# The first chunk of each y stage gathered early, and its late rows added by one-hot matmuls and masks

**Profile.** The page is one execution under the profiler, slowest core; times in us unless marked ns, Lnnn a source line. Parts: engine busy times, 40 slices in busy tenths (PEclk is TensorE's granted clock), DMA queues, the critical chain, the costliest instruction groups (busy, mean ns, idle before and its releaser), DMA issues.

```text
span 1285.4 us, 11550 instructions
## 1 busy us (share of the span) xinstructions
PE 536.1 (42%) x2417; PEld 397.0 (31%) x2417; DVE 747.9 (58%) x1714; ACT 312.4 (24%) x594; POOL 935.9 (73%) x991
## 2 busy tenths in 40 slices
PE   1476555555655555223222212233330567445500
PEld 1243332333333332222222212222220557444500
DVE  6665444545545467798888987767764354332320
ACT  0143222222222322321222222222222222111100
POOL 6777777777777773677777766777777777777775
PEclk9997776677777786665665656666665555555555
DMA  1200111111111110221222212221211000000000
GB/s 27 53 14 14 20 20 20 20 20 20 20 20 20 20 21 26 82 86 53 89 88 89 89 57 73 75 73 48 70 45 44 13 12 11 11 11 11 11 11 8
DMA packets 44727, 48.81 MB, mean 38 GB/s; under 512 B 21402, under 2 KB 41378, under 8 KB 44706
## 3 DMA queue, kind: packets, MB, share of 16 engines
q0 software_dynamic: 31392, 15.74, 7.3%
q1 hardware_dynamic: 13154, 32.76, 7.0%
q10 hardware_dynamic: 160, 0.10, 0.0%
HBM read 26.41 MB, written 22.52 MB: 38 GB/s over the span
## 4 chain that ended last, share of the span: by engine, by line
POOL 59%; issue 24%; DVE 8%; PE 5%; DMA 2%; ACT 1%; POOLq 0%; DVEq 0%; ACTq 0%
POOL x_ring L506 26%; POOL y_ring L506 20%; POOL out_dram L579 12%; PE bank L805 2%; DVE bank L1308 2%; DMA y_ring<-y_by_slot,si_ring 1%; PE bank L775 1%; DVE sc_out L1249 1%; PE bank L795 1%; DVE sc_in L1344 0%; PE bank L676 0%; DVE st L1316 0%; DVE j_parts L1332 0%; DVE cz L1331 0%; DVE rd L1410 0%
## 5 line engine op out<-in xcount | busy, mean ns | idle before, releaser
L506 POOL DMA_INDIRECT y_ring<-y_by_slot,si_ring x392 | 369.9, 944 | 152.2 <-issue 149.1
L579 POOL DMA_INDIRECT out_dram<-o_ring,di_ring x196 | 192.6, 983 | 61.4 <-issue 60.5
L506 POOL DMA_INDIRECT x_ring<-in_x_dram,di_ring x196 | 185.4, 946 | 60.6 <-issue 60.6
L506 POOL DMA_INDIRECT x_ring<-in_x_dram,si_ring x196 | 185.5, 947 | 59.7 <-issue 59.4
L1236 DVE SCALAR_TENSOR_TENSOR hits<-bank,src,place 128x197 f32<-128x197 f32 x196 | 75.1, 421 | 207.6 <-PE bank L628 204.2
L759 PE MATMUL bank<-ident,x1d 128*128 128x128 f32 x196 | 43.7, 379 | 265.8 <-DVE x1d L1319 265.8
L759 PEld LDWEIGHTS bank<-ident,x1d 128*128 128x128 f32 x196 | 35.0, 201 | 269.1 <-issue 253.3
L805 PE MATMUL bank<-wf,ZT 128*128 128x32 f32 x392 | 87.9, 392 | 27.4 <-ACT ZT L1064 27.4
L805 PEld LDWEIGHTS bank<-wf,ZT 128*128 128x128 f32 x392 | 88.1, 332 | 32.9 <-ACT ZT L1064 32.9
L648 PE MATMUL bank<-ident,x_ring 128*128 128x128 f32 x98 | 26.3, 411 | 127.6 <-DMA x_ring<-in_x_dram,si_ring 120.1
L775 PEld LDWEIGHTS bank<-wd,x1T 128*128 128x128 f32 x392 | 77.3, 273 | 3.7
(11 more groups left out here) (273 smaller groups left out, 1274.6 us busy)
## 6 DMA issues: line engine op xcount, KB each, us to landing
xin<-in_x_dram SPq DMA_DIRECT2D x13, 960.0 KB
out_dram<-od SPq DMA_DIRECT2D x13, 960.0 KB
y_ring<-y_by_slot,si_ring POOLq DMA_INDIRECT x392, 2.4
y_by_slot<-T SPq DMA_DIRECT2D x26, 224.0 KB, 2.0
x_ring<-in_x_dram,di_ring POOLq DMA_INDIRECT x196, 2.4
x_ring<-in_x_dram,si_ring POOLq DMA_INDIRECT x196, 2.4
out_dram<-o_ring,di_ring POOLq DMA_INDIRECT x196, 2.1
brow<-in_L_gnn_b_dram SPq DMA_DIRECT2D x1, 192.0 KB
```

The costliest lines, as they stand in the source:

```text
L506: nc.gpsimd.indirect_dma_start(out=ring, out_offset=None, in_=table, in_offset=bass.IndirectOffsetOnAxis(ap=idx[:, s, k:k + 1], axis=0)).t ...
L579: nc.gpsimd.indirect_dma_start(out=out[:, :], out_offset=bass.IndirectOffsetOnAxis(ap=di_ring[:, s, k:k + 1], axis=0), in_=o_ring[:, s, k, ...
```

**Old kernel.**

| | before |
|---|---|
| median of 3 runs (lowest to highest) | 1284.92 us (1284.63 to 1285.05) |
| profiled execution | 1287.22 us, its span 1285.4 us |
| POOL busy | 935.9 us (73%), 991 instructions |
| DVE busy | 747.9 us (58%), 1714 instructions |
| PE busy | 536.1 us (42%), 2417 matmuls |
| ACT busy | 312.4 us (24%), 594 instructions |
| chain that ended last | POOL 59%, issue 24%, DVE 8%, PE 5%, DMA 2% |

**Task.**

```python
x1 = layernorm(x + segment_mean(mlp(x[dst], x[src] - x[dst]), dst))
w_hat = -dinv[dst] * edge_weight * dinv[src]
prop = lambda v: segment_sum(w_hat[:, None] * v[src], dst)
Tx1 = prop(x1)                       # first y stage
Tx2 = 2.0 * prop(Tx1) - x1           # second y stage
out = layernorm(x1 + relu(x1 @ W[0] + Tx1 @ W[1] + Tx2 @ W[2] + b))
```

**Patch.** The first chunk of a y stage is gathered from a second table (`e1_dram`, `e2_dram`) in which the last chunk's rows and the joint row are zero. What it lacks is added later: for each of its 14 slot columns a one-hot matmul brings the 15 late rows (14 slots and the joint row) of every partition to the partition that wants them, VectorE multiplies by a mask `late_at` and reduces over the 15. The dense block that ran beside the first gather, and the order of the dense blocks behind it, are moved by one pair of chunks.

```diff
@@ GpSimd
+            def y_early(table):
+                for k in range(C):
+                    nc.gpsimd.indirect_dma_start(
+                        out=o_ring[:, 0, k, :], out_offset=None, in_=table[:, :],
+                        in_offset=bass.IndirectOffsetOnAxis(ap=early_i[:, k:k + 1], axis=0)).then_inc(s_ge, 16)
...
+            pool.wait_ge(s_e1, 16 * LAST)
+            y_early(e1_dram)
             for v in range(2):
                 pool.wait_ge(s_gx[0][v], LOOPS * (64 * PAIRS[v]))
...
             pool.wait_ge(s_y1, 16 * (LAST + NE + 1))
-            with pool.Fori(0, LOOPS - 1) as i:
-                y_chunk(i * 2, 0, 0, y1_dram)
-                y_chunk(i * 2 + 1, 1, 0, y1_dram)
-            y_chunk(LAST - 1, 0, 0, y1_dram)
-            y_chunk(LAST, 1, 0, y1_dram, pieces=True)
+            y_chunk(1, 1, 0, y1_dram, 0)
+            y_chunk(2, 0, 0, y1_dram, 0)
+            with pool.Fori(1, LOOPS - 1) as i:
+                y_chunk(i * 2 + 1, 1, 0, y1_dram, i * 2)
+                y_chunk(i * 2 + 2, 0, 0, y1_dram, i * 2 + 1)
+            y_chunk(LAST, 1, 0, y1_dram, LAST - 1, pieces=True)
+            pool.wait_ge(s_e2, 16 * LAST)
...
+            y_early(e2_dram)
@@ TensorE
+            def late(stage):
+                for k in range(C):
+                    if k > 3 or stage:
+                        pe.wait_ge(v_late, stage * C + k - 3)
+                    pe.matmul(late_ps[k % 4], whereT[:, k * P:(k + 1) * P], late_rows, start=True,
+                              stop=True).then_inc(t_late, 1)
+                pe.wait_ge(v_late, stage * C + C)
...
+            pe.wait_ge(v_j1, 1)
+            late(0)
...
-            with pe.Fori(0, B_BOTH + 1) as k:
+            with pe.Fori(0, B_BOTH) as k:
                 dense(k, BANKS, P, k * 4)
             carry(2)
-            with pe.Fori(B_BOTH + 1, NK) as k:
+            pe.wait_ge(v_j2, 1)
...
+            late(1)
+            with pe.Fori(B_BOTH, NK) as k:
                 dense(k, BANKS, P, k * 4)
@@ VectorE
+            def add_late(at, stage):
+                for k in range(C):
+                    dve.wait_ge(t_late, (stage - 1) * C + k + 1)
+                    dve.tensor_tensor(picked, late_ps[k % 4].rearrange("p (l f) -> p l f", f=D),
+                                      late_at[:, k, :].rearrange("p (l o) -> p l o", o=1).broadcast_to([P, NL, D]),
+                                      ALU.mult).then_inc(v_late, 1)
+                    dve.wait_ge(v_late, (stage - 1) * C + k + 1)
+                    at.link(dve.tensor_reduce(added_ps[:, k, :], picked.rearrange("p l f -> p f l"), AX, ALU.add))
+
+            def weigh_first(at, stage):
+                dve.wait_ge(s_ge, stage * (16 * C))
...
+                at.link(dve.tensor_tensor(o_ring[:, 0, :, :], o_ring[:, 0, :, :], added_ps, ALU.add))
+                dve.tensor_tensor(sc_in[:, :, 1:C + 1], o_ring[:, 0, :, :].rearrange("p t f -> p f t"),
+                                  spread(w_ps[:, 0:C], C), ALU.mult).then_inc(v_y, 1)
+                scan(at, 0, stage)
...
@@ VectorE, first y stage (both(i) now weighs the chunks 2i + 2 and 2i + 3)
             at = Steps(base)
+            add_late(at, 1)
+            weigh_first(at, 1)
+            weigh(at, 1, 1, 0, 1)
             dense_between(at, 0)
...
-            with dve.Fori(0, B_BOTH) as i:
+            with dve.Fori(0, B_BOTH - 1) as i:
                 at = Steps(i * K_B + base)
                 both(at, i, i + 1, 1)
...
-            weigh(at, 2 * LOOPS - 2, 0, LOOPS - 1, 1, ahead=False)
-            dense_squares_2(B_BOTH)
-            dense_out(at, B_BOTH)
+            weigh(at, LAST - 1, 0, LOOPS - 2, 1, ahead=False)
+            dense_squares_1(B_BOTH)
+            dense_squares_2(B_BOTH - 1)
+            dense_x1(at, B_BOTH)
+            dense_out(at, B_BOTH - 1)
             weigh_end_1(at)
             weigh_end_2(at)
@@ VectorE, second y stage
-            dense_between(at, B_BOTH + 1)
+            dve.wait_ge(v_j2, 1)
+            add_late(at, 2)
+            weigh_first(at, 2)
+            weigh(at, 1, 1, 0, 2)
+            dense_sum(at, B_BOTH, B_BOTH * 4)
+            dense_centre(at, B_BOTH + 1)
+            dense_squares_1(B_BOTH + 1)
+            dense_squares_2(B_BOTH)
+            dense_x1(at, B_BOTH + 1)
+            dense_out(at, B_BOTH)
+            dense_sum(at, B_BOTH + 1, (B_BOTH + 1) * 4)
+            dense_centre(at, B_BOTH + 2)
...
             both(at, C_BOTH - 1, NK - 1, 2, more=False)
-            weigh(at, 2 * C_BOTH, 0, C_BOTH, 2)
             dense_squares_1(NK, TAILP, TAILR)
             dense_squares_2(NK - 1)
             dense_x1(at, NK, TAILP, TAILR)
             dense_out(at, NK - 1)
-            weigh(at, 2 * C_BOTH + 1, 1, C_BOTH, 2)
             dense_sum(at, NK, NK * 4, TAILP, TAILR, [1])
```

More of the change, by code:

```diff
@@ L59, in build @@
     LAST2 = C - 2 * ENDS[-1]
+    NL = C + 1
+    NG = -(-C // 4)
     R = 60
@@ L120, in build @@
         S = sb("S", [P, T, D])
-        T1 = sb("T1", [P, T, D])
+        T1 = sb("T1", [P, TJ, D])
+        early_i = sb("early_i", [P, C], I32)
+        place_0 = sb("place_0", [P, C])
+        late_at = sb("late_at", [P, C, NL])
         x_ring = sb("x_ring", [P, 2, C, 2 * D])
@@ L173, in build @@
         j_sq = sb("j_sq", [P, D])
-        j_y1 = sb("j_y1", [P, D])
-        j_y2 = sb("j_y2", [P, D])
         j_s2 = sb("j_s2", [P, D])
@@ L201, in build, with two_end_tiles @@
         mk_end = end_tiles(sqf[:, :, :])
-        in_end = end_tiles(o_ring[:, :, :, :].rearrange("p a n f -> p (a n) f"))
-        out_end = end_tiles(y_ring[:, :, :, :].rearrange("p a n f -> p (a n) f"))
+        cz_flat = cz[:, :, :].rearrange("p n f -> p (n f)")
+        E2 = D * (2 * ENDS[-1] + 1)
+        def two_end_tiles(flat, third):
+            at = [0, D * (2 * ENDS[0] + 1), D * (2 * (ENDS[0] + ENDS[1]) + 2)]
+            return [flat[:, at[j]:at[j + 1]].rearrange("p (f t) -> p f t", f=D) for j in range(2)] + [
+                third.rearrange("p (f t) -> p f t", f=D)]
+        in_end = two_end_tiles(sc_in[:, :, :].rearrange("p f t -> p (f t)"), cz_flat[:, 0:E2])
+        out_end = two_end_tiles(y_ring[:, 0, :, :].rearrange("p n f -> p (n f)"), cz_flat[:, E2:2 * E2])
+        where = x1d[:, :, :].rearrange("p r f -> p (r f)")[:, 0:C * P].rearrange("p (k q) -> p k q", q=P)
+        whereT_kept = S[:, T - C * P // D:T, :].rearrange("p t f -> p (t f)")
+        whereT = x_ring[:, :, :, :].rearrange("p a n f -> p (a n f)")[:, 0:C * P]
+        late_rows = T1[:, T - C:TJ, :].rearrange("p t f -> p (t f)")
+        picked = mk[:, :, :].rearrange("p f t -> p (f t)")[:, 0:NL * D].rearrange("p (l f) -> p l f", f=D)
+        j_y1 = j_y2 = T1[:, T, :]
         out_2 = mk[:, :, :].rearrange("p f t -> p (f t)")[:, 0:3 * D].rearrange("p (f t) -> p f t", f=D)
@@ L224, in build @@
         nd2_ps = bank[5][:, T:2 * T]
+        late_ps = [bank[i][:, 0:NL * D] for i in range(4)]
+        added_ps = bank[6][:, 0:C * D].rearrange("p (t f) -> p t f", f=D)
+        where_ps = [bank[2], bank[3]]
         st_ps = bank[7][:, 0:4 * R].rearrange("p (k r) -> p k r", r=R)
@@ L234, in build @@
         y1_dram = nc.dram_tensor("y1_by_slot", [P * TJ + P, D], F32, kind="Internal").ap()
+        e1_dram = nc.dram_tensor("y1_early", [P * TJ + P, D], F32, kind="Internal").ap()
+        e2_dram = nc.dram_tensor("y2_early", [P * TJ + P, D], F32, kind="Internal").ap()
         y2_dram = nc.dram_tensor("y2_by_slot", [P * TJ + P, D], F32, kind="Internal").ap()
@@ L245, in build @@
         s_gyend = sem("s_gyend")
+        s_ge = sem("s_ge")
+        s_e1 = sem("s_e1")
+        s_e2 = sem("s_e2")
+        v_where = sem("v_where")
+        t_where = sem("t_where")
+        a_where = sem("a_where")
+        a_whereT = sem("a_whereT")
+        t_late = sem("t_late")
+        v_late = sem("v_late")
         v_ends = sem("v_ends")
@@ L356, in build @@
         y1_st = y1_dram[0:P * TJ, :].rearrange("(p t) f -> p t f", p=P)
+        e1_st = e1_dram[0:P * TJ, :].rearrange("(p t) f -> p t f", p=P)
+        e2_st = e2_dram[0:P * TJ, :].rearrange("(p t) f -> p t f", p=P)
         y2_st = y2_dram[0:P * TJ, :].rearrange("(p t) f -> p t f", p=P)
@@ L432, in _ @@
             sp.dma_start(y2_dram[P * TJ:P * TJ + P, :], zeros[:, 0:D]).then_inc(s_zero, 16)
+            sp.dma_start(e1_dram[P * TJ:P * TJ + P, :], zeros[:, 0:D]).then_inc(s_zero, 16)
+            sp.dma_start(e2_dram[P * TJ:P * TJ + P, :], zeros[:, 0:D]).then_inc(s_zero, 16)
+            none = zeros[:, 0:D].rearrange("p (o f) -> p o f", o=1).broadcast_to([P, NL, D])
+            sp.dma_start(e1_st[:, T - C:TJ, :], none).then_inc(s_zero, 16)
+            sp.dma_start(e2_st[:, T - C:TJ, :], none).then_inc(s_zero, 16)
             with sp.Fori(0, LAST) as c:
                 need(sp, v_y1, c + 1)
+                sp.dma_start(e1_st[:, bass.ds(c * C, C), :], T1[:, bass.ds(c * C, C), :]).then_inc(s_e1, 16)
```

(184 more changed lines are left out.)

**Outcome.** New time over old: 1.0104, so slower.

The kernel became slower: 1299.17 us (median of 6 runs, 1296.53 to 1301.07) against 1284.99 us for the kernel before, run beside it; the ratio is 1.0104, 95% interval 1.0087 to 1.0120. The profiled execution took 1299.71 us, its span is 1297.9 us.

A forecast was written before the change was run, and what follows sets the result against it. GpSimd's indirect DMAs were taken to pace nearly the whole program. Its 27 us gain would be lost waiting for VectorE: gathers end at 1021 us, no earlier, and the first output chunk comes 13 us late, giving 1297 us (1285 to 1307).

The forecast's parts named there:

- The gaps are worth about 27 us to GpSimd: Before each y stage's first gather: filling idle gaps of 21.65 and 8.34 us gains GpSimd alone about 17.5 + 9 = 27 us.
- Adding takes 1.7 us a column and 24 us a stage: VectorE in each y stage: multiplying and reducing 480 elements for each of 14 columns takes 1.7 us each, 24 us together.
- Nothing of the adding is absorbed in stage one, which ends at about 771 us: First y stage: VectorE hardly waits, so all 24 us of adding count; the stage ends about 771 us, against 773 before.
- In stage two VectorE reaches the third chunk at about 845 us, and GpSimd stops from 827 to 846: Second y stage: moved sum and dense block hold VectorE until about 845 us; GpSimd's two-slot ring stops it 827 to 846.
- The last dense block delays the scatter to 1035 us: After chunk 11 of stage two: a full dense block and store make the first output chunk ready about 1035, 13 us late.
- The early gathers of the second stage overhang by some 8 us: Before stage two: one chunk's early gathers, 17.5 us, exceed the 8.34 us gap by some 8 us.
- The strongest way to the other side: Stage two: if VectorE reaches chunk 2 20 us earlier, GpSimd hardly stalls, about 1278 us; faster by over 0.2% got 0.15.

**Why the prediction was right.**

The prediction was 1297 us (1285 to 1307), slower; 1299.17 was measured.

The main cause: at two points VectorE comes too late for GpSimd. The change fills GpSimd's two gaps, but gives VectorE 47.6 us of adding and, in the second y stage, puts a whole dense block ahead of the third chunk (chunk 2) and another one behind the twelfth (chunk 11). GpSimd, whose ring holds two chunks, then stops 21.7 us in that stage and 11.4 us ahead of the scatter, each time for VectorE: more than the early gathers bring. With VectorE's dense work ahead of the third chunk cut to 4 of 60 rows the first stop fell to 1.4 us and the kernel to 1278.83 us; with that behind chunk 11 cut so, the second fell to 3.3 us and the kernel to 1289.72 us.

- **The gaps are worth about 27 us to GpSimd.** Right. With the new order and no adding, the kernel took 1314.05 us when the first chunk was gathered after the whole table and 1285.3 us when it was gathered early: 28.8 us.
- **Adding takes 1.7 us a column and 24 us a stage.** Right: 1.70 and 23.8 us. The estimate came from a like product and a like reduction of 448 elements, 0.62 and 0.93 us; on 480 they took 0.66 and 0.97. The reduction reads across a stride of 32 elements and is the dearer of the two; a reduction of 448 elements along rows took 0.61 us in the kernel before. The Trainium skill, SBUF — State Buffer, section on the DMA port swizzle, says that SBUF has 16-byte lines and that an access which crosses to a new one pays a penalty. The trace agrees, with 0.93 against 0.61 us; but the two reductions also differ in their results (32 and 14 of them), and no run varied the stride alone.
- **Nothing of the adding is absorbed in stage one, which ends at about 771 us.** The time was right, the words were not. The dense block was to last until about 576 us and did until 576.4; the stage's joint row was written at 769.0 us, 3.9 us earlier than before. But without the adding that row was written only 12.2 us earlier, not 23.8: about half of the adding fills time in which VectorE would have waited 13.7 us for the second chunk's rows. The prediction added up VectorE's work step by step, and its sum did not use these words, so the number did not suffer. It did not name the 7.4 us that GpSimd now stops in this stage; GpSimd was through with the stage's gathers at 754.7 us all the same, and the stage's last row waited for VectorE.
- **In stage two VectorE reaches the third chunk at about 845 us, and GpSimd stops from 827 to 846.** Right: 845.4, and the stop lasted from 825.5 to 847.2 us. Between its weighings of the second and the third chunk VectorE was not always busy: of 46 us it waited 10.6 us for TensorE's matmuls of the dense blocks and 1.9 us for ScalarE. Cutting VectorE's own instructions alone was enough to remove 20.3 us of the stop.
- **The last dense block delays the scatter to 1035 us.** Right: it began at 1034.6 us. In the trace of the change VectorE waits 3.4 us there for ScalarE, which waits for the store of that block.
- **The early gathers of the second stage overhang by some 8 us.** Mis-sized: they ended at 772.2 us, 3.2 us after VectorE had written the stage's last row at 769.0 us, because in stage one GpSimd finished at 754.7 us, 10.7 us earlier than before, and so began them sooner. It did not matter: VectorE was at its adding until 794.9 us, long after these rows had come.
- **The strongest way to the other side, 1278 us if VectorE came to the third chunk 20 us earlier.** Taking most of VectorE's dense work away there made just that happen: 20.3 us of stop less and 1278.83 us.

What the order alone costs could be read before only as a part of the sum. Measured: with the order moved, the first chunk gathered late and no adding, 1314.05 us against 1286.78 us beside it. With the early gathers as well, 1285.3 us; with the adding as well, 1299.17 us. Taken in this sequence the three parts are about +27 us for the order, −29 for the early gathers, and +14 for the adding. The kernel before took 1284.99 us beside the change and 1286.78 us beside the other two, so the last part is good to about 2 us; no run keeps the early gathers and the adding in the old order. The 14 us is far less than the 47.6 us that the adding takes: without it VectorE waits 13.7 us in stage one, and 8.8 and 15.8 us in stage two, for chunks that GpSimd has yet to bring.

The 26 further stores are not the cause: with each of them made twice the kernel took 1295.91 us, not more than the change.

**What to carry to other kernels.**

The idle time of the pacing engine can be filled only if its partner has room as well: add up the partner's whole work between two points that both must pass, and look at where its waits lie, before moving work there. A ring of two buffers lets the producer run ahead by two chunks at most (here 35 us), less what it has fetched already: when VectorE began its 46 us without a consumed chunk, at 799 us, GpSimd had 26 us of gathers left before it stopped. What the stretch has beyond that is a stop of the producer, and here the stop came out at the end in full (20.3 us less stop, 20.3 us less time). The same dense work cost some 27 us more here when a whole block of it lay ahead of one chunk and another behind the twelfth, so work that may be done at any time is better kept between the chunks than collected in one stretch. A third order of the blocks was not run.

**What the runs showed of the hardware.**

A GpSimd gather kept its 0.94 us (in the median) and 0.30 us of issue in every run, also beside 52 more stores of 224 KB than before. The Trainium skill, Perfetto Trace Analysis, section on the DMA instruction of GpSimd, says that such a row ends when the descriptors are written and not when the data has moved; the trace agrees, with 0.94 us for the row and 2.4 us from issue to landing. So the pace of the gathers could not be seen to depend on the stores. The stores themselves took longer to land: the median of those into the full table went from 2.0 us before to 2.5 us with 26 more stores and to 2.8 us with 52 more.

In the middle of each y stage GpSimd stood still once for some 2 us with nothing in the profile that it waited for (in stage one 1.97 us before, 2.40 after, 1.93 to 2.65 in the other runs; in stage two 1.99 before, 1.93 after). Both kernels have it, and it was not looked into.
